# A decoder of mixed layers on one core: three steps of the state-space turn placed one unit later, and a block inverse doubled in 64 columns

## What was changed

In the state-space stage three placements in TensorE's queue and two in ScalarE's move by one unit: the second pair of z blocks from behind unit 9 to behind unit 10, the output product from 10 to 11, the transposes `x_part` from 13 to 14; `residual` from 13 to 14 and `moments` from 14 to 15. In the scan, the inverse is gathered in a matrix U of 64 columns (U starts as I + P, and each round adds Q-transposed times U, which is P^(2^k) U), and is applied to X once, in a sixth round. U, P and Q stand in one buffer `UPQ`. GpSimd makes the first U by four additions of the identity (`id0` to `id3`) ahead of the level factors. VectorE adds 64 columns in rounds 1 to 4 and copies X out of `bank[4 + h]` in round 5.

```diff
@@ rwkv_scan, gpsimd
+                    for h in heads:
+                        po.wait_ge(*pool.at(f"bd{h}", it))
+                        tt(UPQ[h][:, 0, :], A2[h][:, 0, :, :].rearrange("p x t -> p (x t)"), eye64[:, :], ALU.add).then_inc(*pool(f"id{h}"))
                     if it + 1 < NT:
                         factors(it + 1)
@@ rwkv_scan, scalar
-                            n = 2 if k < 3 else 1
+                            first = 1 if k < 3 else 2
                             a.wait_ge(*pe.at(f"n{h}{k}", it))
-                            nc.scalar.activation(PQ[h][:, 0:n, :], ...)
+                            nc.scalar.activation(UPQ[h][:, first:, :], ...)
@@ rwkv_scan, vector
-                    for k in range(5):
+                    for k in range(1, 5):
                         for h in heads:
                             v.wait_ge(*pe.at(f"n{h}{k}", it))
-                            nc.vector.tensor_tensor(X[h][:, :, :], bank[4 + h][:, 0:P]..., X[h][:, :, :], ALU.add).then_inc(*dve(f"x{h}{k}"))
+                            nc.vector.tensor_tensor(UPQ[h][:, 0, :], bank[4 + h][:, 0:2 * CH], UPQ[h][:, 0, :], ALU.add).then_inc(*dve(f"x{h}{k}"))
+                    for h in heads:
+                        v.wait_ge(*pe.at(f"n{h}5", it))
+                        nc.vector.tensor_copy(X[h][:, :, :], bank[4 + h][:, 0:P]...).then_inc(*dve(f"x{h}5"))
@@ rwkv_scan, tensor
-                    for k in range(5):
+                    for k in range(6):
                         for h in heads:
                             if k == 0:
                                 t.wait_ge(*act.at(f"q{h}", it))
-                                if h == 0:
-                                    t.wait_ge(*pool.at(f"xa{H1 - 1}", it))
+                            elif k < 5:
+                                t.wait_ge(*act.at(f"n{h}{k - 1}", it))
+                                t.wait_ge(*(dve.at(f"x{h}{k - 1}", it) if k > 1 else pool.at(f"id{h}", it)))
                             else:
-                                t.wait_ge(*act.at(f"n{h}{k - 1}", it))
-                                t.wait_ge(*dve.at(f"x{h}{k - 1}", it))
+                                t.wait_ge(*dve.at(f"x{h}4", it))
+                                t.wait_ge(*pool.at(f"xa{h}", it))
...
                             for s in pairs:
-                                i = mm(bank[4 + h][s, 0:P], Pk[s, :], X[h][s, :, :]..., start=True, stop=True)
+                                if 0 < k < 5:
+                                    i = mm(bank[4 + h][s, 0:2 * CH], Qk[s, :], Uk[s, :], start=True, stop=True)
+                                elif k == 5:
+                                    i = mm(bank[4 + h][s, 0:P], Uk[s, :], X[h][s, :, :]..., start=True, stop=True)
@@ mamba, scalar
-                        if it and k == 13:
+                        if it and k == 14:
                             residual(it - 1)
-                        if it and k == 14:
+                        if it and k == 15:
                             moments(it - 1)
@@ mamba, tensor
-                        if more and k in (7, 9):
-                            z_part(j, k - 7)
-                            z_part(j, k - 6)
-                        if it and k == 10:
+                        if more and k in (7, 10):
+                            z_part(j, 2 * (k // 10))
+                            z_part(j, 2 * (k // 10) + 1)
+                        if it and k == 11:
                             out(it - 1, acf.at("z3", j if more else it))
-                        if j + 1 < TURNS and k == 13:
+                        if j + 1 < TURNS and k == 14:
                             x_part(j + 1)
```

More of the change, by code:

```diff
@@ L693, in rwkv_scan @@
         Ac = [sb(f"rs_Ac{h}", [P, 2, 2, CH]) for h in range(H1)]
-        PQ = [sb(f"rs_PQ{h}", [P, 2, 2 * CH]) for h in range(H1)]
+        UPQ = [sb(f"rs_UPQ{h}", [P, 3, 2 * CH]) for h in range(H1)]
         A2 = [sb(f"rs_A{h}", [P, 4, 2, CH]) for h in range(H1)]
@@ L709, in rwkv_scan @@
         each = lambda name: " ".join(f"{name}{h}" for h in heads) + " "
[L710 removed]
+        pe = signal("tensor", "tr " + each("lv") + each("q") + " ".join(f"n{h}{k}" for k in range(6) for h in heads) + " rp mn y1")
         dve = signal("vector", " ".join(f"ac{h}{l}" for h in heads for l in range(NL)) + " "
[L712 removed]
+                     + " ".join(f"x{h}{k}" for k in range(1, 6) for h in heads) + " rp mt")
         act = signal("scalar", "tm " + each("q") + " ".join(f"n{h}{k}" for k in range(4) for h in heads) + " nn")
[L714 removed]
+        pool = signal("pool", "vs " + each("xa") + each("bd") + each("id"))
         dvf, acf = signal("vector_f", "cum dif"), signal("scalar_f", "ep em")
@@ L989, in body @@
                         for s in pairs:
-                            mm(bank[h][s, 2 * CH:4 * CH], power(h)[s, :], m.ident[s, s], start=True, stop=True)
+                            mm(bank[h][s, 4 * CH:6 * CH], power(h)[s, :], m.ident[s, s], start=True, stop=True)
                         for s in pairs:
@@ L1004, in body @@
+                            Uk, Qk = UPQ[h][:, 0, :], UPQ[h][:, 2, :]
+                            Pk = UPQ[h][:, 1, :] if k else power(h)
+                            if k < 4:
+                                for s in pairs:
+                                    mm(bank[h][s, 4 * CH:6 * CH], Pk[s, :], Qk[s, :], start=True, stop=True)
                             if k < 3:
                                 for s in pairs:
-                                    mm(bank[h][s, 2 * CH:4 * CH], Pk[s, :], Qk[s, :], start=True, stop=True)
```

18 lines of the change are left out of this document (6 added, 12 removed).

## What the kernel has to compute

```
def step(S, inp):
    rt, dt, kt, vt, at, bt = inp
    sa = einsum('bhij,bhj->bhi', S, at)
    S = S * dt[:, :, None, :] + sa[..., None] * bt[:, :, None, :] + vt[..., None] * kt[:, :, None, :]
    y = einsum('bhij,bhj->bhi', S, rt)
    return (S, y)
```

```
xz = x @ in_w;  u, z = split(xz, 2)
u = silu(conv(u));  dt, Bm, Cm = split(u @ xpw)
delta = softplus(dt @ dtw + dtb);  A = -exp(A_log)
h = exp(d_t[..., None] * A) * h + (d_t * u_t)[..., None] * b_t[:, None, :]     # over time
y = einsum('bdn,bn->bd', h, c_t) + u * Dp
out = (y * silu(z)) @ ow;  x = layer_norm(x + out)
```

## Where the time went without the edit

| | |
|---|---|
| median of 3 runs | 3598.76 us (3587.14 to 16188.73) |
| profiled execution, time / span | 3601.07 us / 3599.3 us |
| busy: PE, DVE, ACT, POOL | 2938.0 (82%), 2760.9 (77%), 1921.6 (53%), 2071.5 (58%) |
| scan stage, about 240 to 690 us | PE 383.80, DVE 306.65, ACT 165.73, POOL 211.78 busy; granted clock 0.81 |
| state-space units, 1359.2 to 3179.2 us (1820.00 us) | DVE 1772.90, POOL 1687.26, PE 1679.08, ACT 1357.87 busy; granted clock 0.97 |

### Its profile

One profiled execution on the slowest core, in us unless ns is written; L12 is line 12 of the kernel. 1 busy time (PEld: TensorE's weight loads), 2 busy tenths in 40 slices (PEclk: granted clock), 3 DMA queues, 4 the chain that ended last, 5 costly groups with the idle time before them and its releaser, 6 DMA issues. The chain is left out here.

```text
span 3599.3 us, 49730 instructions
## 1 busy us (share of the span) xinstructions
PE 2938.0 (82%) x18386; PEld 1618.9 (45%) x18386; DVE 2760.9 (77%) x4668; ACT 1921.6 (53%) x3233; POOL 2071.5 (58%) x1116
## 2 busy tenths in 40 slices
PE   8968989657489748899999999999999999758633
PEld 3438888534367513344444443444434444234412
DVE  4566767666411129999999999999999999967588
ACT  2343333214211127678777777778777787524244
POOL 0015445312400116989999999999999999932100
PEclk8878888769699869999999999999999999978856
DMA  1000000000323243444444454444544444420000
GB/s 51 0 1 3 4 4 4 8 21 0 120 93 128 68 117 118 156 145 173 155 146 154 148 175 155 145 158 146 176 155 148 152 153 149 149 95 1 22 0 24
DMA packets 120572, 343.63 MB, mean 95 GB/s; under 512 B 14875, under 2 KB 45554, under 8 KB 119570
## 3 DMA queue, kind: packets, MB, share of 16 engines
q1 hardware_dynamic: 114450, 331.91, 27.5%
q0 software_dynamic: 3072, 6.00, 0.8%
q10 hardware_dynamic: 2816, 2.62, 0.2%
HBM read 328.21 MB, written 14.68 MB: 95 GB/s over the span
## 5 line engine op out<-in xcount | busy, mean ns | idle before, releaser
L2034 POOL TENSOR_TENSOR mb_h<-mb_h,mb_BC 128x1024 f32<-128x1024 f32 x512 | 1218.0, 2399 | 195.8 <-DVE mb_h L2326 194.6
L2326 DVE TENSOR_TENSOR_SCAN mb_h<-mb_dA,mb_bx 128x512 f32<-128x512 f32 x1024 | 1183.1, 1192 | 47.1 <-ACT mb_dA L2189 47.1
L2422 PE MATMUL mb_y<-mb_h,ident 128*128 128x512 f32 x2048 | 943.0, 605 | 57.0 <-POOL mb_h L2034 56.7
L2189 ACT ACTIVATE mb_dA<-mb_delta,mb_A 128x511 f32<-128x511 f32 x1024 | 658.0, 713 | 175.0 <-DVE mb_h L2326 171.6
L2322 DVE TENSOR_TENSOR mb_bx<-mb_du,mb_BC 128x512 f32<-128x512 f32 x1024 | 646.7, 673 | 1.9 <-ACT mb_du L2133 1.9
L2422 PEld LDWEIGHTS mb_y<-mb_h,ident 128*128 128x128 f32 x2048 | 380.5, 192 | 581.4 <-issue 422.9
L250 PE MATMUL mb_p<-mb_xT,mb_in_w 128*128 128x512 f32 x512 | 269.6, 676 | 87.7 <-ACT mb_sz L2093 81.1
L250 PE MATMUL mb_p<-mb_upad,mb_convd 128*128 128x512 f32 x512 | 225.0, 592 | 0.8 <-ACT mb_upad L2081 0.8
L250 PEld LDWEIGHTS mb_p<-mb_xT,mb_in_w 128*128 128x128 f32 x512 | 110.1, 219 | 239.7 <-issue 136.7
L1738 DVE TENSOR_TENSOR me_h<-me_s,me_p 128x320 f32<-128x320 f32 x64 | 31.2, 488 | 220.8 <-ACT me_s L1715 220.8
L1692 POOL DMA_INDIRECT me_y<-expert_results,slot x32 | 31.1, 973 | 258.1 <-DMA expert_results<-me_oe 248.7
(11 more groups left out here) (443 smaller groups left out, 5534.7 us busy)
## 6 DMA issues: line engine op xcount, KB each, us to landing
mb_BC<-mamba_BC SPq DMA_DIRECT2D x256, 1024.0 KB, 5.3
me_W<-in_L_ffn_W SPq DMA_DIRECT2D x24, 1024.0 KB, 9.4
mb_in_w<-in_L_attn_in_proj_w SPq DMA_DIRECT2D x4, 1024.0 KB, 5.1
mb_convd<-in_mamba_taps SPq DMA_DIRECT2D x4, 1024.0 KB, 7.2
expert_rows<-me_zero SPq DMA_DIRECT2D x1, 2560.0 KB, 10.1
x<-in_x SPq DMA_DIRECT2D x4, 512.0 KB, 5.5
me_xe<-expert_rows SPq DMA_DIRECT2D x8, 256.0 KB, 10.6
expert_results<-me_oe ACTq DMA_DIRECT2D x8, 256.0 KB, 7.6
```

The lines of the kernel that those rows point to most:

```text
L2034: tt(hk, hk, buffer(k, it)[:, 1, :, :], ALU.mult).then_inc(*pos(f"hc_{k}{part}"))
L2189: i = av(dA[k % 2][:, c, s, 1:], delta[:, it % 2, mc, 1:], ACT.Exp, scale=A[:, MC * layer(it) + mc, n:n + 1])
L2326: nc.vector.tensor_tensor_scan(h[k % NBUF][:, c, s, :], dA[k % 2][:, c, s, :], bx[s][:, :], 0.0, ALU.mult, ALU.add).then_inc(*dvs(f"sc{s}_ ...
L2422: i = mm(ybank[c][:, :], m.ident[:, :], h[k % NBUF][:, c, s, :], start=False, stop=e == HALF - 1 and s == SU - 1)
```

## On the chip

The edit saved 1.5% of the run time.

| | before | after |
|---|---|---|
| median of 4 runs | 3594.17 us (3587.14, 3589.58, 3598.76 and 16188.73) | 3541.1 us (3535.51 to 3543.65) |
| after / before | | 0.9853, 95% interval 0.9834 to 0.9872 |
| profiled execution, time / span | 3601.07 / 3599.3 | 3535.51 / 3533.7 |
| until the scan's first transposes | 258.17 | 246.06 |
| scan | 423.75 | 401.65 |

The changed kernel is 1.5% faster, 53 us by the medians; the forecast was 3552 us. Without the execution of 16188.73 us the median before is 3589.58 us, and the gain 48.5. Between the two profiled executions lie 65.6 us: 31.2 in the units, 22.1 in the scan, 12.1 in front of the scan, where no instruction was changed, and 0.2 elsewhere.

What follows compares the result with a forecast made beforehand. VectorE, with waits for ScalarE's decay, bounds the units; a chain across engines bounds the scan. 3601.07 less 28 (units) and 19 (scan) gives 3554, or 3552 us at the median; forecast range 3536 to 3568, 8-in-10 range 3534 to 3580.

Steps and rivals of the forecast that it cites:

- The stop at unit 14: State-space units: VectorE's waits for ScalarE's decay at unit 14, 27.1 us over 14 turns, would go.
- `x_part` costs nothing: State-space units: moving these transposes is free, because ScalarE reads them only behind its wait for GpSimd.
- Unit 13: State-space units: VectorE's stops at unit 13 shrink from about 1.3 to 0.7 us in five turns, 2.9 us gained; 0.7 stays.
- a sign of failing: State-space units: the prediction said that it fails if VectorE's stops at unit 13 grow.
- Less 0.1 us a turn for GpSimd: State-space units: 0.1 us a turn taken off the gain, as GpSimd loses the rest that VectorE's stop gave.
- Rounds: Scan: fewer columns per head (832 for 1088) shorten the rounds from 8.26 to 6.86 us, 1.4 an iteration, 22.4 in 16.
- The additions of the identity: Scan: four added GpSimd additions of 0.28 us, 1.1 together, adding nothing to 1.1 us to the end of its factors.
- The collision: Scan: VectorE's base factors wait for GpSimd's overlapping operations, delaying MT; 1.5 to 6 us in all, taken as 3.
- 1: Rival, state-space units: the stop moves to unit 13 and half of 28 us returns, 3566 us; chance 0.10.
- 2: Rival, scan: GpSimd and VectorE collide more, or additions arrive late at round 1; scan gives 4 us, 3567; chance 0.10.
- 3: Rival, scan: thinner rounds leave TensorE at half clock, 48 us lost, 3619 us; chance 0.03.
- 4: Rival: the unit-13 stops go too and the scan gains beyond its columns, 13 and 10 us more, 3529; chance 0.05.

Runs made afterwards that it cites:

- the two parts alone: Kernel before with only the five state-space moves: 3561.52 us, ratio 0.9930; kernel before with only the scan's 64-column inverse: 3568.77 us, ratio 0.9935.
- either half: Changed kernel with only TensorE's z-block and output-product moves kept, 3562.77 us; or with only ScalarE's residual and moments and `x_part` kept moved, 3560.12 us.
- tensor_and_x: Changed kernel with ScalarE's residual and moments back behind units 13 and 14; TensorE's moves, `x_part` included, kept: 3548.53 us, ratio 0.9862.
- u_wide: Changed kernel with each U product in rounds 1 to 4 widened to 128 columns (U and P side by side): 3568.18 us, ratio 0.9924.
- u_twice: Changed kernel with each U product in rounds 1 to 4 issued twice into the same place: 3574.48 us, ratio 0.9934.
- tensor_moves: Changed kernel with residual, moments and `x_part` moved back; only TensorE's z blocks and output product stand later: 3562.77 us, ratio 0.9888.
- scalar_moves: Changed kernel with TensorE's z blocks and output product moved back; only residual, moments and `x_part` stand later: 3560.12 us, ratio 0.9892.
- no_identity: Changed kernel without GpSimd's four additions of the identity, so the inverse lacks a term: 3542.83 us, ratio 0.9852.
- split_softplus: Changed kernel with the second activation (Identity) of the first `softplus3` put between the two halves of unit 13's decay: 3528.22 us, ratio 0.9799.

## Afterwards

### Why the prediction came out right

The forecast was 3552 us, the median is 3541.1, inside the forecast's own range. Of the sum of 47 us, the medians show 53 (48.5 without the one long execution), the two parts alone 51. The forecast started from a median of 3598.76, which a fourth execution moved to 3594.17: 4.6 of the 11 us are that.

- **The stop at unit 14 (27.1 us)** went whole, by the forecast's steps: TensorE not held, z blocks in 3.7 us, the product done before the residual asks, the residual behind the decay. What the step had wrong is how much was needed. I argued from ScalarE's queue alone; the runs show that either half removes this stop and that neither alone keeps more than 17.6 us of the 31.2, because TensorE's chain from the turn's end to unit 11 is 0.9 us a turn behind. "`x_part` costs nothing" was the weakest sentence: its place decides whether TensorE idles 1.76 us twice or 2.63 at a stretch.
- **Unit 13 (2.9 us from five turns, 0.7 left in each)** was mis-sized: every turn now stops 0.84 us, so 13.0 became 11.7 us, 1.3 gained for 2.9. The step that failed is "0.7 us a turn stays": in the nine turns with 0.7 it rose, which the prediction had named as a sign of failing. That VectorE comes there earlier fits it, and so does tensor_and_x, with 0.71 at unit 13 where 0.29 is left at unit 14; no run tests it.
- **Less 0.1 us a turn for GpSimd** was not seen. Waits fell by 29.8 us (27.1 at unit 14, 1.3 at 13, 0.55 once at unit 11, 0.8 in turn 0) and VectorE's busy time by 1.5: 31.2 in place of 28, at the upper bound. A part of that is luck: the start in turn 0 varies by 1.5 us between traces of the same code, and by the means of seven traces and two the units gained 30.2.
- **Rounds (1.4 us an iteration)**: right, and shown to be the columns by u_wide and u_twice. The size is 1.35. At clock 1.00 the one window gave 7.65 us for 6.86; the rest is mostly the stop for instructions.
- **The additions of the identity (0.28 us each)**: 0.49 us each, inside its bounds, and nearly free. **The collision (3 us off)**: base factors of up to 2.18 us, VectorE's queue late at MT in four of 16 iterations by 0.3 to 0.4 us, which makes 1.4 us in place of 3. Sum for the scan 19, measured 22.1 in the pair of traces and 20.2 by the means of seven and two; 16 times 1.35 less 1.4 is 20.2 as well.
- **Rivals.** 1 did not occur in the changed kernel; in tensor_moves and scalar_moves a form of it did (stops of 0.98 at unit 13). 2 is out: no_identity gains nothing. 3 is out: the granted clock in the rounds fell a little (0.86 to 0.82 on the mean from the end of head 0's `q` to `rp`) and rose behind them (0.79 to 0.88, to the next transposes), with 0.83 over the scan in both. Of 4, the stops at unit 13 went only in split_softplus; the scan's part did not come.
- **The two profiled executions** differ by 12 us more than the change explains. Whoever had taken the difference of the traces for the gain would have found 66 us.

### What to carry to other kernels

When a stop on the busiest engine is traced to a queue, look also for the chain that is next behind it: here two moves each removed the stop and each alone gave half, because a chain through TensorE at the turn's end, with an idle stretch and in one of the two cases a lowered clock, was waiting 0.9 us behind. A small independent piece of work is worth placing by what it does to TensorE's idle stretches, not by its own 1 us. And splitting a unit's step between the two halves of the next one (1.15 us moved by half a unit) gained 12.8 us where moving the whole of it gained 2.
